# Routing the MLP of 256 tokens through three 128-token slots instead of two tiles times two experts

## The edit

The MLP runs over three slots of 128 tokens: u = 0 and 1 are the two tiles, each with the weights of the expert that most of the core's tokens use; u = 2 (`LAST`) holds the tokens of the other expert, at most 128 of the 256, gathered by a product with a 0/1 matrix. Early in the kernel TensorE counts the tokens of expert 0, VectorE compares the count with 128, GpSimd makes the mask `few` and two column offsets, TensorE ranks the few tokens and loads the two offsets into registers. The MLP's weights lie by expert, and each of its matmuls takes its moving operand at register plus constant. The slot's result goes back to the tokens' rows by a product with the turned matrix and is added ahead of the weighted sum. All outputs are as before. The masking of the MLP's input is gone, and two of the fillers at the front (one `warm_start`, one `warm_gate`).

```diff
-        gu_hi, gu_lo = sb("gu_hi", [P, KD * E * GU], F32R), sb("gu_lo", [P, KD * E * GU], F32R)
-        down_hi, down_lo = sb("down_hi", [P, UNITS, E * D], F32R), sb("down_lo", [P, FULL, E * D], F32R)
+        w_hi, w_lo = sb("w_hi", [P, E * EXPERT], F32R), sb("w_lo", [P, E * EXPERT], F32R)
...
+        def gu_at(j, k):
+            return KD * 2 * WIDE * j + k * 2 * PARTS[j]
...
+        gather, scatter = sb("gather", [P, NT, P]), ctx_hi[:, 1]
+        few_norm, few_factor = sb("few_norm", [P, 1]), sb("few_factor", [P, 1])
...
+            def scatter_out():
+                act.wait_ge(turned_few_mm, 1)
+                copy(scatter[:, :, :], ps[:, H(0), 2 * P:4 * P].rearrange("p (t n) -> p t n", t=NT)).then_inc(scatter_r, 1)
+
+            def few_high():
+                act.wait_ge(down_mm, 2)
+                act.wait_ge(few_factor_r, 1)
+                copy(few_out_hi[:, :], ps[:, down_bank(LAST), 0:D], few_factor[:, :]).then_inc(few_hi_r, 1)
 
...
+            def few_of_two():
+
+                dve.wait_ge(few_mm, 1)
+                dve.tensor_scalar(few_is1[:, :], ps[:, FEW, NT:NT + 1], float(TOK // 2), None, ALU.is_le).then_inc(few_is1_r, 1)
+
+            def few_ranks():
+                dve.wait_ge(rank_mm, 1)
+                dve.tensor_copy(few_rank[:, :], ps[:, FEW, 0:NT]).then_inc(rank_r, 1)
...
+            def few_low():
+                dve.wait_ge(few_hi_r, 1)
+                dve.scalar_tensor_tensor(out=few_out_lo[:, :], in0=ps[:, down_bank(LAST), 0:D], scalar=few_factor[:, :],
+                                         in1=f32(few_out_hi[:, :]), op0=ALU.mult, op1=ALU.subtract).then_inc(few_lo_r, 1)
+
+            def add_few(t):
+                dve.wait_ge(scattered, t + 1)
+                dve.tensor_tensor(res[:, t, 0:D], ps[:, scatter_bank(t), 0:D], res[:, t, 0:D], ALU.add).then_inc(x3_few, 1)
+
             def result(t):
+                dve.wait_ge(x3_few, t + 1)
                 dve.wait_ge(out_factor_r, t + 1)
-                dve.wait_ge(down_mm, t + 1)
-                weighted_sum(res[:, t, 0:D], ps[:, H(t), 0:D], out_factor[:, 0, t:t + 1], res[:, t, 0:D]).then_inc(y_v, 1)
-                dve.wait_ge(y_v, t + 1)
-                second = ps[:, H(t), D:2 * D]
-                if t == NT - 1:
-                    second = ps[:, G(t), 0:D]
-                    dve.wait_ge(down_mm, t + 2)
-                weighted_sum(y[:, t, :], second, out_factor[:, 1, t:t + 1], res[:, t, 0:D]).then_inc(y_r, 1)
...
             fixed_columns()
             idle_zeros()
@@ -785,9 +849,11 @@
             positions()
             split_hi(0)
             split_lo(0)
+            few_of_two()
             split_lo(1)
             fuse(0)
             fused_l(0)
+            few_ranks()
             split_hi(3)
             split_lo(2)
...
             add_cross(1)
             mlp(0, 0)
             mlp_low(1)
+            h_low(0, 0)
             mlp(0, 1)
             mlp(0, 2)
-            h_low(0, 0)
+            h_low(0, 1)
             mlp(1, 0)
-            h_low(0, 1)
+            mlp_low(2)
             mlp(1, 1)
+            h_low(0, 2)
             mlp(1, 2)
+            mlp(2, 0)
+            h_low(1, 0)
             split_left_lo()
-            h_low(0, 2)
-            h_low(1, 0)
+            mlp(2, 1)
             h_low(1, 1)
+            mlp(2, 2)
             h_low(1, 2)
+            h_low(2, 0)
+            h_low(2, 1)
+            h_low(2, 2)
+            few_low()
+            add_few(0)
             result(0)
+            add_few(1)
             result(1)
...
+            def few_factors():
+                pool.wait_ge(few_norm_r, 1)
+                pool.tensor_scalar(few_factor[:, :], few_norm[:, :], few_norm[:, :], 2.0, ALU.mult, ALU.mult
+                                   ).then_inc(few_factor_r, 1)
+
+            def before_mask():
+                pool.wait_ge(idle_set, 1)
+                pool.affine_select(out=before[:, :], in_=f32(idle[:, 0:P]), pattern=[[-1, P]], compare_op=ALU.is_ge,
+                                   fill=1.0, base=0, channel_multiplier=1).then_inc(before_set, 1)
+
+            def places():
+                pool.iota(place[:, :], pattern=[[1, P]], base=0, channel_multiplier=0).then_inc(place_set, 1)
+
+            def few_tokens():
+
+                pool.wait_ge(few_is1_r, 1)
+                pool.wait_ge(pick_v, 1)
+                pool.tensor_scalar(few[:, :], pick[:, 0, :], few_is1[:, :], None, ALU.is_equal).then_inc(few_r, 1)
+                pool.tensor_scalar(expert_at[:, 0:1], few_is1[0:1, :], float(EXPERT), None, ALU.mult)
+                pool.tensor_scalar(expert_at[:, 1:2], few_is1[0:1, :], -float(EXPERT), float(EXPERT), ALU.mult, ALU.add
+                                   ).then_inc(expert_at_r, 1)
+
+            def gathers():
+
+                pool.wait_ge(few_r, 1)
+                pool.tensor_scalar(many_half[:, :], few[:, :], -0.5, 0.5, ALU.mult, ALU.add).then_inc(many_r, 1)
+                pool.wait_ge(place_set, 1)
+                pool.wait_ge(rank_r, 1)
+                for t in range(NT):
+                    last = pool.tensor_scalar(gather[:, t, :], place[:, :], few_rank[:, t:t + 1], few[:, t:t + 1],
+                                              ALU.is_equal, ALU.mult)
+                last.then_inc(gather_r, 1)
...
+            def few_count():
+
+                pe.wait_ge(pick_v, 1)
+                for t in range(NT):
+                    last = mm(ps[:, FEW, NT:NT + 1], ones[:, :], pick[:, 0, t:t + 1], t == 0, t == NT - 1)
+                last.then_inc(few_mm, 1)
+
+            def few_places():
+
+                pe.wait_ge(before_set, 1)
+                pe.wait_ge(few_r, 1)
+                mm(ps[:, FEW, 0:NT], before[:, :], few[:, :], True, False)
+                for t in range(1, NT):
+                    last = mm(ps[:, FEW, t:NT], ones[:, :], few[:, t - 1:t].to_broadcast([P, NT - t]), False, t == NT - 1)
+                last.then_inc(rank_mm, 1)
+
+            def expert_offsets():
+
+                pe.wait_ge(expert_at_r, 1)
+                return tuple(pe.value_load(expert_at[0:1, e:e + 1], min_val=0, max_val=EXPERT) for e in range(E))
+
             def mlp_input_t(t):
-                for e in range(E):
-                    pe.wait_ge(mi_r, E * t + e + 1)
-                    last = by_expert_t(t, e, G(t))
+                pe.wait_ge(x3_r, t + 1)
+                for k in range(KD):
+                    last = pe.transpose(ps[:, G(t), k * P:(k + 1) * P], res[:, t, k * P:(k + 1) * P], ident[:, :])
                 last.then_inc(mit_mm, 1)
 
-            def gate_up(t, j):
-
-                o = ps[:, part_bank(t, j), 0:2 * PARTS[j]]
-                for k in range(KD):
-                    pe.wait_ge(mit_hi_r, KD * t + k + 1)
-                    n = GU_CHUNK + KD * j + k
-                    pe.wait_ge(w_lo_r[n % RING], turn(n))
-                    for e in range(E):
-                        mm(o, t_hi[:, k, e, tile(t)], gu_part(gu_hi, j, k, e), k + e == 0, False)
-                        mm(o, t_hi[:, k, e, tile(t)], gu_part(gu_lo, j, k, e), False, False)
-                pe.wait_ge(mit_lo_r, t + 1)
-                for k in range(KD):
-                    for e in range(E):
-                        last = mm(o, t_lo[:, k, e, tile(t)], gu_part(gu_hi, j, k, e), False, k + e == KD + E - 2)
+            def few_input_t():
+
+                pe.wait_ge(x3_r, NT)
+                pe.wait_ge(gather_r, 1)
+                o = ps[:, input_bank(LAST), :]
+                for k in range(KD):
+                    for t in range(NT):
+                        mm(o[:, k * P:(k + 1) * P], res[:, t, k * P:(k + 1) * P], gather[:, t, :], t == 0, t == NT - 1)
+                pe.wait_ge(norm_half_r, NT)
+                for t in range(NT):
+                    last = mm(o[:, D:D + 1], gather[:, t, :], norm_half[:, t:t + 1], t == 0, t == NT - 1)
+                last.then_inc(mit_mm, 1)
+
+            def scatter_t():
+                pe.wait_ge(gather_r, 1)
+                for t in range(NT):
+                    last = pe.transpose(ps[:, H(0), (2 + t) * P:(3 + t) * P], gather[:, t, :], ident[:, :])
+                last.then_inc(turned_few_mm, 1)
+
+            def of_slot(u, w, at, n):
+
+                return w[:, bass.ds(at_few + at if u == LAST else at_many + at, n)]
+
+            def gate_up(u, j):
+
+                n = 2 * PARTS[j]
+                o = ps[:, part_bank(u, j), 0:n]
+                for k in range(KD):
+                    pe.wait_ge(mit_hi_r, KD * u + k + 1)
+                    if u == 0:
+                        chunk = GU_CHUNK + KD * j + k
+                        pe.wait_ge(w_lo_r[chunk % RING], turn(chunk))
+                    mm(o, slot(t_hi, u, k), of_slot(u, w_hi, gu_at(j, k), n), k == 0, False)
+                    mm(o, slot(t_hi, u, k), of_slot(u, w_lo, gu_at(j, k), n), False, False)
+                pe.wait_ge(mit_lo_r, u + 1)
+                for k in range(KD):
```

(195 more changed lines are left out.)

78 lines of the change are left out of this document (44 added, 34 removed).

## The program it belongs to

```python
# x: 32 x 64 x 256 tokens; a first cross-attention layer with a gate, then this layer
vm = expert_mask(token_type_ids)[..., None]     # token and the next one both of type 1
x = rms_norm(hidden_states, ln_in_w)
mixed = jnp.where(vm, x @ v_qkv, x @ l_qkv)
... # rotary, causal attention over 64 tokens, 16 heads
hidden_states = residual + jnp.where(vm, ctx @ v_dense, ctx @ l_dense)
... # cross-attention, added to hidden_states
mi = rms_norm(hidden_states, ln_post_attn_w)
v_out = jax.nn.silu(mi @ v_gate) * (mi @ v_up) @ v_down     # 256 -> 688 -> 256
l_out = jax.nn.silu(mi @ l_gate) * (mi @ l_up) @ l_down
hidden_states = hidden_states + jnp.where(vm, v_out, l_out)
```

## Where the time went without the edit

| | |
|---|---|
| time, median of 3 | 84.06 us (84.05 to 84.46) |
| span of the profiled execution, slowest core | 82.4 us |
| spans of the 8 cores | 80.9 to 82.4 us |
| granted TensorE clock, mean of each core | 0.997 to 1.000 |
| TensorE busy | 76.7 us, 93% |
| VectorE busy | 42.5 us, 52% |
| ScalarE busy | 48.5 us, 59% |
| GpSimd busy | 30.2 us, 37% |
| chain that ended last, share of TensorE | 74% |

### One profiled run, no edit

One profiled execution on the slowest core, in us unless ns is written; L12 is line 12 of the kernel. 1 busy time (PEld: TensorE's weight loads), 2 busy tenths in 40 slices (PEclk: granted clock), 3 DMA queues, 4 the chain that ended last, 5 costly groups with the idle time before them and its releaser, 6 DMA issues.

```text
span 82.4 us, 1644 instructions; the slowest of 8 cores (80.9 to 82.4 us)
## 1 busy us (share of the span) xinstructions
PE 76.7 (93%) x617; PEld 62.0 (75%) x617; DVE 42.5 (52%) x118; ACT 48.5 (59%) x117; POOL 30.2 (37%) x36
## 2 busy tenths in 40 slices
PE   3999999999999899999987999999999999999960
PEld 3997775767978678878845697688898788877950
DVE  2002996699698976046955442242429054741720
ACT  6025438486999867859998768941996122801000
POOL 3700000002303940006808996399389930000000
PEclk9999999999999999999999999999999999999999
DMA  0968999703994023000000087741200000000011
GB/s 0 287 116 278 308 297 291 292 14 88 275 404 193 4 56 127 0 0 0 0 8 0 4 251 179 215 171 17 110 0 0 0 0 0 0 8 0 15 48 64
DMA packets 3321, 8.48 MB, mean 103 GB/s; under 512 B 369, under 2 KB 882, under 8 KB 3314
## 3 DMA queue, kind: packets, MB, share of 16 engines
q1 hardware_dynamic: 3314, 8.38, 32.7%
HBM read 8.12 MB, written 0.26 MB: 102 GB/s over the span
## 4 chain that ended last, share of the span: by engine, by line
PE 74%; ACT 9%; DMA 8%; DVE 3%; SPq 2%; issue 1%; DVEq 0%
PE ps L930 62%; DMA w_l<-in_w_gate_m 8%; PE ps L1171 5%; ACT gu_hi L294 3%; PE ps L1072 3%; ACT ckblk L294 2%; DVE top L707 2%; PE ps L1261 2%; ACT ctx_hi L294 1%; DVE kblk L702 1%; ACT sm L422 1%; DVE y L590 1%; ACT t_hi L294 1%; SPq L265 1%; ACT res L294 0%
## 5 line engine op out<-in xcount | busy, mean ns | idle before, releaser
L850 POOL TENSOR_TENSOR gu_lo<-stage,gu_hi 128x1024 fp32r<-128x1024 f32 (+1 forms) x6 | 12.8, 2146 | 8.1 <-ACT gu_hi L294 8.1
L930 PE MATMUL ps<-idle 128*128 128x256 f32 x33 | 9.5, 403 | 1.4 <-DVE idle L593 1.4
L930 PE MATMUL ps<-gu_hi,t_hi 128*128 128x512 f32 (+1 forms) x24 | 9.4, 391 | 0.1
L930 PE MATMUL ps<-gu_lo,t_hi 128*128 128x512 f32 (+1 forms) x24 | 8.9, 371 | 0.0
L854 POOL TENSOR_TENSOR rms<-mean_sq,minus_half 128x1 f32<-128x1 f32 x6 | 3.4, 559 | 14.3 <-ACT sm L309 9.9
L930 PEld LDWEIGHTS ps<-idle 128*128 128x128 f32 x33 | 6.8, 263 | 2.3 <-DVE idle L593 1.4
L707 DVE TENSOR_REDUCE top<-ps 128x8 fp32r<-128x512 f32 x8 | 5.2, 687 | 3.2 <-PE ps L930 3.2
L850 POOL TENSOR_TENSOR down_lo<-stage,down_hi 128x1024 fp32r<-128x1024 f32 (+1 forms) x3 | 6.0, 2030 | 1.5 <-ACT down_hi L294 1.5
L930 PE MATMUL ps<-gu_hi,t_lo 128*128 128x512 f32 (+1 forms) x24 | 6.0, 371 | 0.0
L930 PE MATMUL ps<-down_hi,h_hi 128*128 128x256 f32 (+1 forms) x18 | 5.8, 329 | 0.0
L930 PE MATMUL ps<-qkv_hi,t_hi 128*128 128x512 f32 (+1 forms) x16 | 5.7, 357 | 0.0
(11 more groups left out here) (177 smaller groups left out, 184.1 us busy)
## 6 DMA issues: line engine op xcount, KB each, us to landing
stage<-in_w_gu SPq DMA_DIRECT2D x4, 512.0 KB, 6.0
stage<-in_w_qkv SPq DMA_DIRECT2D x4, 384.0 KB, 8.7
stage<-in_w_down SPq DMA_DIRECT2D x2, 512.0 KB, 4.0
stage<-in_w_gu SPq DMA_DIRECT2D x2, 352.0 KB, 3.4
stage<-in_w_dense SPq DMA_DIRECT2D x1, 512.0 KB, 10.0
xw<-in_xw SPq DMA_DIRECT2D x1, 384.0 KB, 3.5
w_late<-in_w_late SPq DMA_DIRECT2D x1, 384.0 KB, 6.0
gxf<-in_gxf SPq DMA_DIRECT2D x1, 314.0 KB, 6.3
```

Source lines behind the costliest of these rows:

```text
L850: pool.tensor_tensor(lo, stage[0:rows, n % RING, 0:cols], f32(hi), ALU.subtract).then_inc(w_lo_r[n % RING], 1)
L930: return pe.matmul(o, lhs, rhs, start=start, stop=stop, skip_group_check=True)
```

## On the chip

New time over old: 1.018, so slower.

The changed kernel takes 85.98 us (median of 6, 85.31 to 86.17) against 84.15 us before: the ratio is 1.018, with a 95% interval of 1.014 to 1.022. It is 1.8 us slower, where 1.5 us less had been forecast.

The account below looks back on a forecast made before the run. TensorE was taken to bound the kernel from the end of cross-attention to the last output operation. The sum was 84.1 - 3.9 (TensorE) + 1.0 (VectorE end) + 0.6 (gathered slot) + 0.8 (front) = 82.6 us, range 80.9 to 84.8 us.

Parts of the forecast that it names:

- 0.8 us for the front: At the front, counting expert offsets over three engines and TensorE's two register reads were to add 0.8 us.
- 3.9 us less TensorE work: From cross-attention's end to the last output: 5.8 us saved on gate, up and down products, 1.9 us of added work back.
- 0.6 us of drain for the gathered slot: In the MLP, the gathered slot has nothing to hide its first turn, ScalarE copy and low part: about 0.6 us more.
- gate and up products: MLP gate and up matmuls: both tiles cost 15.1 us, and a quarter less saves 3.8 us.
- down products: MLP down products: about 3.8 and 4.2 us for the tiles become 6.1 us for three slots, saving about 2 us.
- turning the third slot, with its drain: Seven more TensorE matmuls turning the gathered slot, 0.8 us, plus about 0.6 us for its unhidden first turn, copy and low part.
- gather, scatter, less input turns: On TensorE: gathering input 0.9 us, turning gather matrices 0.2 us, scattering 0.5 us, halved input turns minus 0.5 us.
- from the start of the last down product to that of the last output operation: After the last matmul VectorE has most of four 0.48 us operations instead of one, about 1 us more.
- its 4.73 us for 24 products: Price basis in the MLP: 24 gate and up matmuls, read as two parts of one tile, 864 columns per operand.
- The strongest rival: Register addresses slow 256-column MLP pairs from 0.12 to 0.18 us, front wait 2 us: about 86 us; slower overall 0.19.

## Review

### Why the prediction was wrong

The change was forecast at 82.6 us (80.9 to 84.8), 0.70 for faster; it took 85.98 us against 84.15 us.

**The main cause.** The kernel is 1.8 us slower because an early register load leaves TensorE idle on some cores, the clock then falls on some of them, and the slowest core sets the time. TensorE loads two expert offsets into registers at about 14 us, and this holds up its program until about 1.7 us after GpSimd has written them: the two loads with their register operations and checks take 1.5 us themselves. GpSimd's write of one offset takes 0.2 us on most cores and 0.8 to 1.0 us where it begins while VectorE makes the low part of a weight chunk (0.96 us), with which it then ends. On exactly those of the profiled cores (two of eight in the changed kernel, three of eight with the front alone in the old one) the work that TensorE had been given ran out and it stood idle for 0.5 to 0.8 us. On one of these five the granted clock then fell to 1.2 GHz, mostly under 512-column products, and the stretch ahead of the MLP was 1.6 us longer again. That the idle stretch brings the fall rests on this one trace and on the runs without the early load, in which no core fell. The metric is the slowest of eight cores, and each of the six launches of the change had at least one at 83.2 to 84.1 us with a mean clock of 0.980 or below, beside 81.6 us on average for the others. With the load alone moved 2 us later in TensorE's program the kernel took 84.55 us and no core fell; with constants in its place 83.84 us. With nothing but this front added to the old kernel it took 85.74 us against 84.25 us, the middle of four launches: 85.04 and 85.36 us where no clock fell, 86.13 and 86.59 us where one core fell to 0.980.

**The failed step: 0.8 us for the front, added as one number for all cores.** The front is the counting of the experts' tokens and the wait for the two offsets. On six of eight profiled cores of the changed kernel the first gate and up product came at most 0.15 us late, since the 0.3 us that the front had grown were given back just ahead of that product, where the MLP's masked input copies and half of its turns had gone. But with the gap it came 0.85 us later, and with the low clock 2.4 us later. The forecast saw the load and the loss of two fillers, and asked how much waiting it made, not whether an idle TensorE keeps its clock, nor what the slowest of eight draws looks like.

**The second failed step, and the larger: the saving in the MLP was 1.3 us, where 3.9 us less TensorE work and 0.6 us of drain for the gathered slot had made it 3.3 us.** Of the 3.4 us between forecast and measured time 2.0 us are this and 1.6 us the front, less 0.2 us at the end. The front turned the sign: without gap and low clock the kernel would have lain within the range (83.84 us with constant offsets), but 1.2 us above the forecast. By starts of products in the timelines of core 0 before and core 7 of the change, in us:

| term | forecast | measured |
|---|---|---|
| gate and up products | -3.8 | 15.5 to 13.0 us, -2.6 |
| down products | -2.0 | 8.0 to 6.1 us, -1.9 |
| turning the third slot, with its drain | +1.4 | 1.9 to 3.4 us, +1.4 |
| gather, scatter, less input turns | +1.1 | +1.7 |
| from the start of the last down product to that of the last output operation | +1.0 | +0.8 |

The column counts were right: parts that waited for nothing took half of what they did (1.40 us against 2.80 us). The forecast read its 4.73 us for 24 products as two parts of one tile; they are the last part of tile 0 and the first of tile 1, with the same 864 columns, so the price stands. The gate and up term fell 1.2 us short, and 0.95 us of it are waits in those same two parts. A part of one tile is half as long as it was, but its tanh, two VectorE products, turn and split are not, and the high part of tile 1's input stood behind three other ScalarE operations, two of which waited for turns on TensorE. With constant offsets, and that copy and its turn moved forward, the kernel took 82.56 us against 83.84 us without the move, and these two parts took 2.46 us instead of 3.41 us. The gather was undersized: its input products and the four for the norms took 1.26 us instead of 0.9 us.

**The strongest rival met the time by luck and was half right in its cause.** It gave 86 us, from slow register addresses (0.18 us instead of 0.12 us for a 256-column product) and a 2 us wait at the front; with its own prices, for the 51 down products, the sum is nearer 86.9 us. The addresses cost 0.1 us in all (24.75 against 24.65 us from the first gate and up product to the last down product), as the 46 register instructions for them, 1.8 us together, ran while products did. The front was the place, but by an idle 0.8 us and the clock behind it.

**What adds up.** From the turn of the first attention's probabilities to the last output operation the kernel before takes 69.0 us. The slowest core of the change takes 70.8 us there, 1.8 us more, as measured. With constant offsets it is 68.4 us, 0.6 us less, where 0.4 us was measured, and with the later load 69.0 us, the same, where 0.3 us more was measured; this 0.2 to 0.3 us is not placed. With constants and the new order it is 67.2 us, 1.7 us less, as measured.

### What to carry to other kernels

A value that one engine computes and TensorE's program must read is to be loaded well after the value is ready, and with long work ahead of the load; even behind eight 512-column products it left TensorE idle for 0.30 us here and cost 0.5 us, but the clock did not fall. Whether more fillers ahead of the early load would have done as well was not tried. When the value comes late on some cores alone, look at what the other engines run at that moment: here every late one had met the same VectorE operation. When a change halves the products of a stage, count the other engines' operations for each part and look up the order in which they stand, as the chain that was hidden will set the pace. With a slowest-core metric, a loss that falls on about one core in four (9 of 32 here) was a loss in each of the six launches.

### What the runs showed of the hardware

- From the write of the second offset to the next product behind two register loads it took 1.68 to 1.72 us wherever TensorE ran dry (cores 0 and 6 of the changed kernel; cores 0, 5 and 6 of the old kernel with the new front alone), while products issued before ran on. In between stand two loads of 0.49 and 0.31 us and four register instructions, 1.5 us in all; they took as long when the value had been there for 3.8 us. The Trainium skill, "TensorE: Matmul & The Clock Gate", section "Architectural detail: the array is 16× 32×32, not 1× 128×128", gives TensorE a queue of 64 instructions; the trace agrees in kind: core 3 of the changed kernel had products to run for 2.4 us after its offsets stood.
- The same GpSimd instruction on one element, with an integer result, took 0.21 us on some cores and 0.99 to 1.03 us on others; its neighbour took 0.18 us or 0.82 to 0.99 us. On no profiled core were both slow. All 16 slow writes on the 40 profiled cores with this code began while VectorE ran a 128x768 subtraction of two SBUF operands (0.96 us) and ended within 0.08 us of its end; the fast ones had begun or ended before it. That the one holds up the other is read from this coincidence; no run moved the subtraction.
- An idle stretch of 0.8 us was followed by the low clock on core 6 of the changed kernel and not on core 0 of the same execution, and one of 0.5 us on three cores of the old kernel with the new front by none. What decides it stays open; in these runs the clock fell only with the early load in the program: of 184 cores of the three kernels with the load moved or gone none was below 0.989, of 144 of the kernel before none below 0.994.
- A moving operand at register plus constant cost TensorE next to nothing: 256-column products started every 0.12 us with it as without, and the stretch with all 105 of them took 24.75 us against 24.65 us.
